# Graph kernel, first layer's preparation: edge groups located by a two-level search on TensorE, degrees taken elsewhere, two histograms gone

### What does this kernel compute?

```
def _L0_gnn_ref(x, edge_index, W, b):
    ...
    deg = jax.ops.segment_sum(jnp.ones_like(dst, dtype=x.dtype), dst, num_segments=n)
    dinv = jnp.where(deg > 0, jax.lax.rsqrt(deg), 0.0)
    norm = dinv[src] * dinv[dst]
    xw = x @ W
    msgs = xw[src] * norm[:, None]
    agg = jax.ops.segment_sum(msgs, dst, num_segments=n)
    return jax.nn.relu(agg + b)
...
def _hconv(x, W, b, src, dst, n):
    xt = x @ W
    ...
    D = jax.ops.segment_sum(ones, src, num_segments=n)
    B = jax.ops.segment_sum(ones, dst, num_segments=n)
    ...
    m = jax.ops.segment_sum(xt[src], dst, num_segments=n) * Binv[:, None]
    out = jax.ops.segment_sum(m[dst], src, num_segments=n) * Dinv[:, None]
    return out + b
...
x = x + _L0_gnn_ref(_layernorm(x, axis=-1), edge_index, ...)
x = x + _L0_ffn_ref(_layernorm(x, axis=-1)[None], ...)
x = x + _L1_gnn_ref(_layernorm(x, axis=-1), edge_index, ...)
x = x + _L1_ffn_ref(_layernorm(x, axis=-1)[None], ...)[0]
```

### Which lines change?

Group places come from a search instead of a histogram: DVE marks, for each of the 640 group starts, the partition whose 400 sorted targets contain it (`reached`, `sel`), PE picks that partition's targets by five f32 matmuls of 401 columns, and DVE compares and counts (`less`, with an accumulator) to the edge's number. The packed list holds three numbers for an edge instead of one (source tile and target, source's low bits, target), 600 KB instead of 195 KB, and each gathered window is three times as wide. Target degrees come from the gathered targets: one-hots `marks` by DVE, added over edges by PE. Source degrees come from the matrix: ACT adds up each row of it, in the third sum, with an accumulator (`count_rows`). Both histograms remain only in the general branch.

The LayerNorm's statistics of two of the five row groups move to DVE; the normalised rows are scaled by `dinv` at once. Sixteen quads (`AHEAD`) run in the preparation block, and all further quads run 16 ahead of the sum; the quarters are ordered by halves of the targets, so that the first half needs 16 quads only. The bound of the product's scale and its roots, and one inverse of degrees, move into slots of superblock 4, and the fold of slice weights moves there from slots 2 and 20 to 19 and 28. SP issues two row groups, then the packed list, then the other rows, then weights.

```
-STEP = 8
-WROWS = E // STEP + STEP
+KW = 3
+AHEAD = 16
...
+        def keys_turn_pe(pe, b):
+            pe.wait_ge(w_in[b].sem, 16)
+            if b >= 3:
+                pe.wait_ge(w_one.sem, b - 2)
+            if b == 4:
+                pe.wait_ge(w_low.sem, 1)
+            three = win[:, b, :].rearrange("p (e w) -> p w e", w=KW)
+            for w in range(KW):
+                bank = ps[LBANK[b]] if w == 1 else ps[KBANK[b]]
+                last = nc.tensor.matmul(bank[:, w * P:(w + 1) * P], three[:, w, :], ident[:] if w else quarters[:],
+                                        start=True, stop=True)
+            last.then_inc(w_trn.sem, 1)
+        def keys_degrees_pe(pe, b):
+            pe.wait_ge(w_one.sem, b + 1)
+            for j in range(5):
+                last = nc.tensor.matmul(ps[1][:, 5 * b + j:5 * b + j + 1], marks[:, b, j * P:(j + 1) * P], one16[:],
+                                        start=True, stop=True)
+            if b == NSB - 1:
+                last.then_inc(d_mm.sem, 1)
+        def keys_dve(dve, b):
+            dve.wait_ge(w_trn.sem, b + 1)
+            bank = ps[KBANK[b]]
+            g = slice(b * P, (b + 1) * P)
+            nc.vector.scalar_tensor_tensor(rk2[:, g, :], g5[:, g].unsqueeze(2).to_broadcast([P, P, 2]), -float(NC) / 4,
+                                           bank[:, 0:P].unsqueeze(2).to_broadcast([P, P, 2]), ALU.mult, ALU.add)
+            nc.vector.scalar_tensor_tensor(marks[:, b, :].rearrange("p (g r) -> p g r", r=GN),
+                                           nodes.rearrange("p (g r) -> p g r", r=GN), float(b * SB),
+                                           bank[:, 2 * P:3 * P].unsqueeze(2).to_broadcast([P, P, GN]),
+                                           ALU.add, ALU.is_equal).then_inc(w_one.sem, 1)
+        def keys_act(act, b):
+            act.wait_ge(w_trn.sem, b + 1)
+            nc.scalar.copy(slo2[:, b * P:(b + 1) * P, :], ps[LBANK[b]][:, P:2 * P].unsqueeze(2).to_broadcast([P, P, 2])
+                           ).then_inc(w_low.sem, 1)
...
+        def row_sums_act(act, g):
+            act.wait_ge(x_gr[g].sem, 16 if g < 4 else 32)
+            for c in range(5 * g, 5 * g + 5):
+                last = nc.scalar.activation(Z[:, c, 0:F], XR[:, c, :], ACT.Copy, accum_out=stats[:, c, 0:1])
+            last.then_inc(l_m.sem, 1)
...
+        def scaled_rows_act(act, g):
+            for c in range(5 * g, 5 * g + 5):
+                nc.scalar.activation(Z[:, c, 0:F], XR[:, c, :], ACT.Identity, bias=lnshift[:, c:c + 1],
+                                     scale=lnscale[:, c:c + 1]).then_inc(l_z.sem, 1)
+        def high_rows_act(act, g):
+            for c in range(5 * g, 5 * g + 5):
+                act.wait_ge(l_z.sem, l_z.at(c + 1))
+                nc.scalar.copy(XH2[:, c, 0:F], Z[:, c, 0:F]).then_inc(l_hi.sem, 1)
+        def low_rows_dve(dve, step, g):
+            if g < ONES_DVE:
+                dve.wait_ge(l_hi.sem, l_hi.at(5 * g + 5))
+            else:
+                dve.wait_ge(l_z.sem, l_z.at(5 * g + 5))
+                for c in range(5 * g, 5 * g + 5):
+                    last = nc.vector.tensor_copy(XH2[:, c, 0:F], Z[:, c, 0:F])
+                step(last)
+            for c in range(5 * g, 5 * g + 5):
+                nc.vector.tensor_tensor(XH2[:, c, F:2 * F], Z[:, c, 0:F], XH2[:, c, 0:F], ALU.subtract)
...
+                nc.vector.tensor_tensor(head, ids[:, 1, 0:1], cap, ALU.min)
+                step(nc.vector.tensor_copy(nxf, nxt))
+                step(nc.vector.tensor_scalar(reached, g5, head, None, ALU.is_le))
+                nc.vector.scalar_tensor_tensor(sel, g5, nxf, reached, ALU.is_le, ALU.subtract).then_inc(r_sel.sem, 1)
...
+                for b in range(NSB):
+                    dve.wait_ge(r_row.sem, b + 1)
+                    step(nc.vector.tensor_scalar(less, ps[b][:, 0:EW], bound5[:, b:b + 1], ps[b][:, EW:EW + 1],
+                                                 ALU.is_lt, ALU.add, accum_out=startf[:, b:b + 1]))
+                nc.vector.tensor_scalar(first, startf, float(E), 0.0, ALU.min, ALU.max).then_inc(w_pos.sem, 1)
...
+                for g in range(ONES_DVE):
+                    row_statistics_dve(dve, step, g)
+                dve.wait_ge(tab_in.sem, 1)
+                for b in range(NSB):
+                    keys_dve(dve, b)
...
+                step(nc.vector.scalar_tensor_tensor(lnscale[:], rstd[:], FIX, dinv[:], ALU.mult, ALU.mult))
...
+                for q in range(AHEAD):
+                    quad_dve(dve, q)
+                    if q >= 5 and q % 3 == 2:
+                        low_rows_dve(dve, step, q // 3 - 1)
+                low_rows_dve(dve, step, 4)
...
-                with dve.Fori(0, trips // 2) as i:
-                    for b in range(2):
-                        onehots(dve, i * 2 + b, b, 1, i * 2 + b)
...
+                pe.wait_ge(r_sel.sem, 1)
...
+                    nc.tensor.matmul(ps[b][:, 0:EW + 1], sel[:, b * P:(b + 1) * P], numbers[:, ET:2 * ET + 1],
+                                     start=True, stop=True).then_inc(r_row.sem, 1)
+                for b in range(NSB):
+                    keys_turn_pe(pe, b)
+                    if b:
+                        keys_degrees_pe(pe, b - 1)
...
-                for j in range(3, trips):
-                    count(pe, trips + 1 + j, j % 2, 0, trips + 1 + j)
...
+                for g in range(ONES_DVE, NSB):
+                    row_sums_act(act, g)
+                    row_squares_act(act, g)
+                    if g < NSB - 1:
+                        keys_act(act, g - ONES_DVE)
+                for b in range(NSB - 1 - ONES_DVE, NSB):
+                    keys_act(act, b)
...
+                scaled_rows_act(act, 0)
+                for q in range(AHEAD):
+                    quad_act(act, q)
+                    if q % 3 == 2 and q < 14:
+                        g = q // 3
+                        if g < ONES_DVE:
+                            high_rows_act(act, g)
+                        if g < 4:
+                            scaled_rows_act(act, g + 1)
...
+                rows(0)
+                rows(1)
+                sp.wait_ge(y_ready.sem, 3)
+                sp.dma_start(packed_dram[0:E * KW].rearrange("(p j) -> p j", j=EW * KW),
+                             triple[0:ER].rearrange("p j w -> p (j w)")).then_inc(st.sem, 16)
+                sp.dma_start(packed_dram[E * KW:(E + P) * KW].rearrange("(p j) -> p j", p=1), padkeys[0:1, :]
+                             ).then_inc(st.sem, 16)
+                for g in range(2, 5):
+                    rows(g)
...
                     pool.indirect_dma_start(
-                        out=win[:, b, :], out_offset=None, in_=packed_dram.rearrange("(n o) -> n o", o=STEP),
+                        out=win[:, b, :], out_offset=None, in_=packed_dram.rearrange("(n o) -> n o", o=KW),
                         in_offset=bass.IndirectOffsetOnAxis(ap=first[:, b:b + 1], axis=0),
-                        bounds_check=WROWS - 1, oob_is_err=False).then_inc(f_gx.sem, 16)
...
-        QUARTERS = [(fh, h) for fh in range(KF) for h in range(2)]
+        QUARTERS = [(fh, h) for h in range(2) for fh in range(KF)]
...
+            if 1 <= G <= NSB:
+                sp.wait_ge(o_kb.sem, 5 * (G - 1) + k + 1)
...
-                if q == 0:
-                    pe.wait_ge(q_ev.sem, q_ev.at(QB * (b + 1)))
+                if q % 2 == 0:
+                    pe.wait_ge(q_ev.sem, q_ev.at(QB * b + AHEAD * (h + 1)))
...
+            pe.wait_ge(fo_pr.sem, fo_pr.at(1))
+            pe.wait_ge(b_in.sem, b_in.at(2))
...
-                    for b in range(-1, NSB):
+                    for b in range(NSB):
                         for s in range(QB):
-                            if b + 1 < NSB:
-                                quad_pe(pe, (b + 1) * QB + s)
-                            if b == NSB - 1 and s == 2:
+                            if b * QB + s + AHEAD < QUADS:
+                                quad_pe(pe, b * QB + s + AHEAD)
+                            if b == NSB - 1 and s == 18:
                                 pe.wait_ge(q_ev.sem, q_ev.at(QUADS))
+                                bound_pe(pe)
+                            if b == NSB - 1 and s == 19:
                                 fold_turn_pe(pe)
-                            if b == NSB - 1 and s == 20:
+                            if b == NSB - 1 and s == 28:
                                 fold_pe(pe)
-                            if b >= 0:
-                                quarter_pe(pe, b, s // 8, s % 8)
+                            quarter_pe(pe, b, s // 8, s % 8)
...
+                    dve.wait_ge(o_kb.sem, 5 * NSB)
+                    step(nc.vector.tensor_reduce(deg[:, 0, 0:NC], parts_of[:, :, :].rearrange("p g c -> p c g"), AX.X, ALU.add))
+                    inverse(step, 0)
+                    unscaling(step)
...
+                    def count_rows(g, k):
```

(15 more changed lines are left out.)

582 lines of the change are left out of this document (296 added, 286 removed).

### What did one profiled run look like?

One profiled execution on the slowest core, in us unless ns is written; L12 is line 12 of the kernel. 1 busy time (PEld: TensorE's weight loads), 2 busy tenths in 40 slices (PEclk: granted clock), 3 DMA queues, 4 the chain that ended last, 5 costly groups with the idle time before them and its releaser, 6 DMA issues. The chain is left out here.

```text
span 1409.8 us, 20986 instructions
## 1 busy us (share of the span) xinstructions
PE 1270.2 (90%) x8083; PEld 884.5 (63%) x8083; DVE 611.8 (43%) x1515; ACT 398.8 (28%) x948; POOL 206.3 (15%) x206
## 2 busy tenths in 40 slices
PE   4757999997998899999999999999999817999993
PEld 4644777774554664446777644457777615888883
DVE  7688777834775451311333342232322271222321
ACT  3556666624774340100000000010122301222220
POOL 3200000001332000000000000000000004777762
PEclk9955999999999999999999999999999858999997
DMA  5002222331000315556665444568754253666665
GB/s 162 10 2 100 102 72 79 117 118 40 1 0 1 118 33 155 151 153 151 130 135 124 139 129 151 156 156 191 147 118 93 61 189 107 159 147 151 156 145 131
DMA packets 253623, 158.08 MB, mean 112 GB/s; under 512 B 171665, under 2 KB 242622, under 8 KB 253326
## 3 DMA queue, kind: packets, MB, share of 16 engines
q1 hardware_dynamic: 242606, 141.44, 36.3%
q0 software_dynamic: 10912, 15.24, 6.3%
HBM read 81.02 MB, written 37.88 MB: 84 GB/s over the span
## 5 line engine op out<-in xcount | busy, mean ns | idle before, releaser
L849 PE MATMUL bank<-weights,agg_in_out 128*128 128x320 f16 x2000 | 274.8, 299 | 0.0
L863 PE MATMUL bank<-weights 128*128 128x512 f16 x1250 | 270.3, 379 | 1.2 <-issue 1.2
L849 PEld LDWEIGHTS bank<-weights,agg_in_out 128*128 128x128 f16 x2000 | 195.7, 98 | 76.2
L863 PEld LDWEIGHTS bank<-weights 128*128 128x128 f16 x1250 | 122.2, 98 | 148.6 <-issue 1.6
L1017 PE MATMUL bank<-weights,agg_in_out 128*128 128x320 f16 x1000 | 162.8, 301 | 0.1
L681 POOL TENSOR_TENSOR shift<-shift,rstd 128x5 f32<-128x5 f32 x15 | 3.6, 243 | 944.3 <-ACT rstd L686 944.3
L994 ACT CAST weights<-bank 128x500 f16<-128x500 f32 x160 | 114.1, 722 | 78.5 <-PE bank L983 78.5
L1017 PEld LDWEIGHTS bank<-weights,agg_in_out 128*128 128x128 f16 x1000 | 92.7, 98 | 28.6 <-ACT weights L994 0.4
L2102 PE MATMUL bank<-weights 128*128 x448 | 105.4, 384 | 0.7 <-ACT weights L2118 0.4
L2087 PE MATMUL bank<-wk,weights 128*128 128x256 f32 (+1 forms) x512 | 104.3, 357 | 1.8 <-issue 1.8
L1645 DVE SCALAR_TENSOR_TENSOR wk<-bank,inverse_degree,wk 128x256 f32<-128x256 f32 x50 | 24.0, 480 | 181.7 <-ACT wk L1837 181.7
(11 more groups left out here) (359 smaller groups left out, 1467.8 us busy)
## 6 DMA issues: line engine op xcount, KB each, us to landing
weights<-counts_source_target SPq DMA_DIRECT2D x50, 800.0 KB, 4.6
counts_source_target<-weights SPq DMA_DIRECT2D x5, 4000.0 KB, 13.3
weights<-in_L_ffn_W SPq DMA_DIRECT2D x32, 512.0 KB
weights<-in_L_ffn_W SPq DMA_DIRECT2D x4, 1024.0 KB, 6.1
rows_and_gates<-normed SPq DMA_DIRECT2D x1, 3300.0 KB, 12.1
token_out<-residual SPq DMA_DIRECT2D x1, 3200.0 KB, 19.6
out<-token_out SPq DMA_DIRECT2D x1, 3120.0 KB
residual<-in_x SPq DMA_DIRECT2D x4, 640.0 KB, 8.2
```

What stands on the lines that cost most here:

```text
L849: last = nc.tensor.matmul(bank, source[:, 5 * k + c, part * F + fh * P:part * F + fh * P + P], MB[:, k, c, h * HALF:(h + 1) * HALF], start ...
L863: last = nc.tensor.matmul(ps[j][:, :], MB[:, k, c, j * P:(j + 1) * P], source[:, 5 * k + c, :], start=(k == 0 and c == 0), stop=(k == 4 an ...
```

### How fast was the old version?

| what | value |
|---|---|
| median of 3 runs | 1410.55 us (1409.84 to 1413.46) |
| the profiled execution's own time | 1411.55 us |
| its span in the trace | 1409.8 us |
| PE busy | 1270.2 us, 90% of the span |
| DVE, ACT, POOL busy | 611.8, 398.8, 206.3 us |
| preparation block | 7.98 to about 97.5 us |
| quads alone, before the first sum | 97.5 to 130.3 us |
| first sum, five superblocks | 130.3 to 322.6 us |
| third sum, first pass over rows begins | 515.25 us |

### Did it help?

The edit saved 3.5% of the run time.

The changed kernel takes 1361.4 us, the median of 4 runs (1359.31 to 1362.17); the kernel before took 1410.19 on the same chip (4 runs). The ratio is 0.9649, with a 95% interval of 0.9628 to 0.9669, so 3.5% faster. The profiled execution took 1362.17, its span is 1360.4 (1409.8 before).

The account below looks back on a forecast made before the run. PE was taken to wait for serial ahead-work until 130.29 us, then run without a gap. The terms -55.3 + 4.5 + 1.2 = -49.6 gave 1362.0 for the profiled execution, 1361 against the median; range 1351 to 1374.

Parts of the forecast that it names:

- the case named likeliest: Whole kernel: the forecast as worked out, 1361 us, taken as 1356 to 1367, chance 0.66.
- large term: Work ahead of the sums: without histograms and 16 quads, the first sum starts at 75 instead of 130.29, gaining 55.3 us.
- Start and `sel`: Start of the preparation: DVE begins at 8.4 us, and its five steps finish `sel` by 10.7.
- step 2: PE's search in the preparation: five f32 matmuls of 401 columns take 8.1 us, to 18.9; compare and clamp end at 19.8.
- step 3: GpSimd's five gathers: issued every 1.48 us from 20.8, first landing 25.7, last 31.6, nothing added for triple width.
- step 4: ACT's statistics of three row groups at 5.0 us each, plus keys, table load and roots, end at 41.9; scale and shift 42.5.
- step 5: End of preparation: ACT needs 28 us for normalising and copies, to 70 to 72; first sum starts at 75.
- Into the sums: Work moved into the sums: sixteen quads, 3.5 us, and the product's scale bound, 1.0; together +4.5, bounds 3.5 to 7.
- The counting: Third sum: ACT counts source degrees in 125 Activations at 0.72 us, delaying only the first group's low rows, +1.2 us.
- (C): Third sum: ACT's counting at 0.92 us a step sets the pace, +17 us, total 1377; chance 0.09.
- (B): Preparation: late gathers, or ACT and DVE taking turns, start the sums at 84 to 87, total 1371; chance 0.16.

### Why was the prediction right, step by step?

The forecast was 1361, the measured median 1361.4, so the case named likeliest came about. Its large term was right for the reason given: the histograms and 16 quads stood ahead of the sums in one serial chain, and their time went. Inside that term several sizes were off and cancelled. That the forecast lay within the range is the mechanism's doing; that it hit to 0.4 us is luck.

- *Start and `sel`.* DVE begins at 7.94 and the search at 10.62; 8.4 and 10.7 were forecast.
- *The search (step 2).* It took 5.74 us where I took 8.1. The two prices of the earlier trace rows belong to the two levels of PE's clock. I took the lower level, rightly for the start, but as a duration shared out (0.52), where the records step by 0.43, or 0.67 for 401 columns; and the last four records ran at the upper level. The other arrival was further off: the packed list was to land 3.5 us after its issue at 13, and landed some 8.8 after its issue at 11.88. So the list, not the positions, sets the first gather, at 21.56 against 20.8: nearly the right date, for another reason. The search done twice shows it, and the two kernels on the order of transfers show that the list is slow mostly by itself. The scaling from the 3300 KB table was the fault: a sum of bytes over a rate, where the list alone kept no more busy than about five of the 16 transfer engines.
- *The gathers (step 3).* They are issued every 1.38 us (1.48 forecast), so three times the width costs nothing in the issue. The first reaches PE 6.3 after its issue (27.87), where 4.88 was taken for the landing.
- *Statistics and keys (step 4).* A group's statistics took the 5.0 of the forecast, but from 22.34 to 27.28, not up to 24, since the rows landed late. The keys of gather 0 came late too (29.55 for 28), so that ACT idles 2.27 for them where the forecast had 4. The first normalised row came at 42.78 (42.5 forecast), and moving the keys took 2.3 off it: the pause was on the path.
- *The tail (step 5).* ACT needed 25.0 us, not 28. The price was the error: ten copies at 0.40 and sixteen at 0.69 are durations, while the rows start 0.29 to 0.31 and about 0.57 apart. Against it stands the block's edge, 4.16 for the 1.80 that I took over from the kernel before.
- *Into the sums.* +4.3 was measured for +4.5, and the last superblock alone is 4.2 longer, where the quads went. The sum over five superblocks takes 4.0 more with the quads in it, by the kernel with 32 ahead. The agreement to 0.2 is luck again: in the traces that do the same work it is +2.0 to +4.7, and it goes with PE's granted clock.
- *The counting.* 0.72 us a step as forecast, late in the first group alone, +0.5 where +1.2 was forecast: ACT has two low rows at once when banks wait already, which I had not counted.
- *Rivals.* ACT as the pace of the third sum (C) did not come about, but the kernel with more counting shows that its threshold is real: the changed kernel has 1.86 us to spare in its second group, that one is 0.9 over in each. The longer ahead-stage (B) was half right on the gathers and wrong on the end. The step of 0.63 for 640 columns, worked out from the Trainium skill ("ScalarE: Activation LUTs", "What ACT_TABLE_LOAD costs"), is not what these rows show: with the accumulator read behind each, they step by the full 0.72.

Open: why the list keeps no more than about five transfer engines busy; whether the loading of code is what DVE waits for at the edge, since the idle time there is 1.80, 4.16 and, with all 32 quads ahead, 3.04 us in kernels that all jump; and what PE waits for in the 5.34 us of that last kernel.

### What carries over to other kernels?

Add up a preparation as dates on one chain, and ask at each date which of two arrivals is the later one: here the expensive-looking search hid behind a plain store, and a wait in one engine's order cost 2.3 us, for a copy of 0.37. Price a run of like instructions by the step of their starts, not by their duration; the step also tells PE's level where the clock column does not. A share of busy time over the span hides a threshold such as 25 countings and 5 low rows in 27 us: work it out for the stage, since two small instructions a block were enough to cross it.

### What the hardware did that I had not expected

- With the taken branch behind another one in the code, DVE idled 4.16 us at the block's edge, and 1.31 with the taken branch in front. Cutting the degree work out of the skipped branch made no difference (4.30). It is no fixed price of a jump: the kernel before, whose taken branch lay behind as well, idled 1.80.
- A store of 600 KB from 125 partitions to DRAM took 6.9 us with no row loads behind it, at a transfer engines' share of 0.30, and some 8.8 (an estimate) beside row loads.
- f32 matmuls stepped by 1.67 ns a column, whether 401 columns wide or 256, and by 0.84 ns once PE's clock was up. The clock column showed 1.00 on both sides of the turn at 14.8.
